# Later sends of the expert answers in a two-layer transformer kernel: a longer lag that is made up more slowly

## The chip, the cores and the metric

The kernel runs on one core of a Trainium2 chip. The metric is the device time of one execution in microseconds; the kernel before takes 362.78 us (median of 3 runs, 362.62 to 363.05). All stages of the two layers are one program: TensorE (PE), VectorE (DVE), ScalarE (ACT) and GpSimd (POOL) each work through their own list of instructions, SyncE (SP) issues most transfers, and semaphores tie the lists together.

## The reference, cut to what matters

The input is 8 sequences of 256 tokens with 128 features. Each of two layers has a mixing part and a feed-forward part, with a layer norm behind each. The change lies in the first layer's feed-forward part, a mixture of 8 experts of which each token uses 2:

```python
x2d = x.reshape(bs * slen, dim)
top_scores, token_idx, counts = _route(x2d, gate_w, E, top_k)        # the 2 best of 8 experts per token
routed_in = x2d[token_idx] * top_scores[:, None]                     # 4096 rows, sorted by expert
...
h = jax.nn.silu(xe @ w1[e]) * (xe @ w3[e])                           # 128 -> 352, for each expert
out = out + h @ w2[e]                                                # 352 -> 128
...
out = jnp.zeros((bs * slen, dim)).at[token_idx].add(routed_out)      # each token's two answers are added
```

What follows is a linear attention (second layer, mixing part) and a gated MLP with two hidden 512 x 512 layers.

## The kernel before, in words

**Routing.** While the first part of layer one runs, each token's row (128 features, its score, and the row of the answer that belongs to it) is scattered by GpSimd into a table `routed` in HBM, sorted by expert (`scatter`, line 467). Each expert's rows fill whole tiles of 128; there are at most 39 tiles (`SLOT_TILES`), of which the first 15 (`AHEAD`) are taken in two phases before all tokens are routed.

**The expert stage** runs over the 39 tiles. For tile t SyncE loads the 128 rows (`load_rows`, line 376), TensorE turns (transposes) them (line 1782), ScalarE and VectorE split them into a high and a low part, TensorE multiplies with w1 and w3 (lines 1617 to 1619), ScalarE and VectorE form the gated product (lines 746, 1321), TensorE turns it (1806), VectorE copies it (1328), TensorE multiplies with w2 (1817), and ScalarE writes the answer over the first 128 columns of the row tile (line 752) and counts it in the semaphore `mo["out"]`. TensorE's list is written out by tiles: in step t it turns tile t, does the first products of tile t-1, turns the product of t-3 and does the last product of t-4. So answer t-4 belongs to the step that turns tile t.

**The answers go out** by GpSimd (`store_answers(t)`, lines 562 to 569): it waits until a given number of answers is counted, and starts an indirect transfer of tile t's 128 answers to the table `answers` in HBM. The number is t + 1, plus a lag that shrinks with t (line 563). Between the stores from 14 on GpSimd prepares weights of later stages, one piece behind each store (`prepare`, lines 509 to 547). The stores of the first 15 tiles count in `mo["stored_ahead"]`, those of later tiles in one of three semaphores `mo_out`.

**Who waits for the stores** (SyncE, in this order of its program):

```python
for t in range(AHEAD, SLOT_TILES - FLY, FLY):      # t = 15, 18, 21, 24, ...; FLY = 3
    load_rows(t, FLY)
    if t == AHEAD + 2 * FLY:
        sp.wait_ge(mo["stored_ahead"], 16 * AHEAD)
        sp.dma_start(ff_h[1], A["ff_h"][:, FF_TILES:, :]).then_inc(ld["ff_h1"], 16)
```

The first 15 row tiles live in the buffer `xT_in`, and the second 1 MB of the MLP's hidden weights (`ff_h[1]`, line 412) is loaded into the same buffer. Its copy stands behind the load of tile 23 and ahead of the load of tile 24, and waits until all 15 stores have landed. A load of tile t itself waits until tile t-3 is turned. Row tiles from 15 on live in a ring of 11 rooms (`RING`), so the load of tile 26 and later ones wait also for the store of the tile 11 before. Behind tile 36's load SyncE waits for the stores up to tile 28, fetches the first tokens' answers (`load_answers`, line 405), and then loads tiles 37 and 38. ScalarE and VectorE split `ff_h[0]` and `ff_h[1]` in pieces of 128 x 512 between the tiles, those of `ff_h[1]` from the step of tile 27 on (lines 781, 1377).

Of the kernel before, what the change touches and what calls it, by code (L numbers as in the profile page):

```python
# [81 lines left out]
def alone(engine, carrier):  # L82

    engine.sem_inc(carrier, 1)
# [7 lines left out]
def wait(engine, semaphore, value):  # L92

    if not isinstance(value, int) or value > 0:
        engine.wait_ge(semaphore, value)


def build(nc, A, out):
# [5 lines left out]
    with ctx:  # L104
# [3 lines left out]
        def sems(prefix, names):  # L108
            return {n: ctx.enter_context(nc.semaphore(f"{prefix}_{n}")) for n in names.split()}
# [136 lines left out]
        def routed_row(t):  # L246
            return rows_ahead[:, t, :] if t < AHEAD else rows_in[:, (t - AHEAD) % RING, :]
# [73 lines left out]
        mo = sems("mo", "tr hi lo up act1 hid hid_tr hidT down out stored_ahead")  # L321
# [118 lines left out]
        def _(pool):  # L440
# [119 lines left out]
                    split_bout(n - 7)  # L560

            def store_answers(t):
                pool.wait_ge(mo["out"], t + 1 + max(0, 4 - t // 2))
                wait(pool, mo_out[t % FLY], 16 * ((t - AHEAD) // FLY))
                alone(pool, carrier["pool"])
                nc.gpsimd.indirect_dma_start(  # L566
                    answers[:, :], bass.IndirectOffsetOnAxis(ap=routed_row(t)[:, AT_DEST:AT_DEST + 1].bitcast(u32), axis=0),
                    routed_row(t)[:, 0:D], None).then_inc(mo["stored_ahead"] if t < AHEAD else mo_out[t % FLY], 16)
# [47 lines left out]
            for t in range(31):  # L616
                store_answers(t)
                if t >= AHEAD - 1:
                    prepare(t - AHEAD + 1)
            def attention_first():  # L620
                store_answers(31)
                answers_sum(0)
                store_answers(32)
                answers_sum(1)
                x2_root(0)
                store_answers(33)
                store_answers(34)
                x2_root(1)
                low_x2(0)
                store_answers(35)  # L630
                answers_sum(2)
                pool.wait_ge(wt["ff_lo"], 2 * FF_TILES)
                pool.memset(own_column, 0.0).then_inc(at["ones"], 1)
                pool.wait_ge(at["ones"], 1)
                for c in range(GROUP_HEADS):
                    last = pool.memset(own_column[:, c, c * HEAD_DIM:(c + 1) * HEAD_DIM], 1.0)
                last.then_inc(at["ones"], 1)
                store_answers(36)
                low_parts(0, 0)
                store_answers(37)  # L640
                low_x2(1)
                store_answers(38)
                low_parts(0, 1)
                x2_root(2)
                answers_sum(3)
                low_parts(1, 0)
                low_x2(2)
                x2_root(3)
                answers_sum(4)
# [1586 lines left out]
```

## Time and profile before

| What | Value |
|---|---|
| Timed runs before, median (lowest to highest) | 362.78 us (362.62 to 363.05) |
| Profiled execution, own time | 360.1 us |
| Its span, first to last instruction | 358.3 us |
| Mean granted TensorE clock | 0.983 |
| Busy share PE / PEld / DVE / ACT / POOL | 88% / 81% / 73% / 59% / 48% |
| Stores of answers (line 566) | 39, about 1.0 us of GpSimd each, first start 109.35, last 190.34 |

PE is the matrix products and PEld the weight loads that run beside them. A time in a row is counted from the start of the span. "idle before" in square brackets is how long the engine stood still in front of that instruction, and what ended it. A load's row on SPq is only its issue; when the data land is not in that row. The granted clock is a share of 2.4 GHz, so 0.50 is 1.2 GHz.

### The profile page before, as it was taken

The page shows a single profiled execution, that of the slowest core. Times are in us where ns is not written, and L with a number is a line of the kernel's source. Part 1 is how long each engine was busy: PE and PEld are TensorE (multiplying, and loading weights), DVE is VectorE, ACT ScalarE, POOL GpSimd, SP SyncE. Part 2 cuts the span into 40 slices and gives each one's busy share as a digit, 9 for nine tenths or more (in the row PEclk, how much of TensorE's full clock was granted, in tenths as well). Part 3 has the DMA queues.
Part 4 walks back from the last instruction along what each step waited for, and adds up shares of the span by engine and source line. Part 5 has one row for each costly group of instructions (what it writes and reads, how often), then busy time and mean ns, then how long its engine had stood idle before and what let it go on. Part 6 is the DMA issues. An engine that isn't in the chain of part 4 may idle for free.

```text
span 358.3 us, 8839 instructions
## 1 busy us (share of the span) xinstructions
PE 316.8 (88%) x2692; PEld 288.6 (81%) x2692; DVE 260.8 (73%) x865; ACT 209.9 (59%) x430; POOL 173.4 (48%) x237
## 2 busy tenths in 40 slices
PE   3799999975889999999957899999788999999990
PEld 1688989865869998998956688887678999999990
DVE  2558888876885588577873899978795777766831
ACT  2354777646534455554457698895567766867330
POOL 1014576864465648965677776664020434224200
PEclk9999999999899999999998999999999999999996
DMA  7990001121134515223303000000000000000001
GB/s 261 427 398 19 17 31 33 37 62 37 53 94 124 200 55 177 53 66 86 111 30 127 6 2 2 3 3 2 3 1 2 0 16 16 15 15 4 13 16 31
DMA packets 17034, 23.73 MB, mean 66 GB/s; under 512 B 3424, under 2 KB 14176, under 8 KB 16208
## 3 DMA queue, kind: packets, MB, share of 16 engines
q1 hardware_dynamic: 13712, 17.97, 15.5%
q0 software_dynamic: 2272, 4.69, 3.9%
q10 hardware_dynamic: 1008, 0.53, 0.5%
q8 instruction: 23, 0.38, 0.4%
q14 instruction: 19, 0.16, 0.1%
HBM read 17.45 MB, written 6.73 MB: 68 GB/s over the span
## 4 chain that ended last, share of the span: by engine, by line
PE 46%; DVE 15%; issue 8%; POOL 5%; ACT 3%; POOLq 0%; DVEq 0%; ACTq 0%
PE ps L1985 9%; PE ps L1986 8%; PE ps L1617 6%; PE ps L1817 4%; PE ps L1619 4%; PE ps L1618 4%; PE ps L2048 3%; PE ps L1806 2%; POOL sb_w_lo L587 2%; DVE sb_stage L1321 2%; PE ps L1945 1%; ACT sb_stage L746 1%; DVE sb_x_in L1507 1%; DVE sb_stage L1328 1%; DVE sb_rows_of L955 1%
## 5 line engine op out<-in xcount | busy, mean ns | idle before, releaser
L1985 PE MATMUL ps<-sb_w_hi,sb_fh_hi 128*128 128x256 f32 x256 | 61.0, 283 | 1.4 <-DVE sb_w_lo L925 0.7
L1986 PE MATMUL ps<-sb_w_lo,sb_fh_hi 128*128 128x256 f32 x256 | 59.7, 278 | 0.0
L1985 PEld LDWEIGHTS ps<-sb_w_hi,sb_fh_hi 128*128 128x128 f32 x256 | 48.2, 188 | 2.5 <-issue 1.1
L1986 PEld LDWEIGHTS ps<-sb_w_lo,sb_fh_hi 128*128 128x128 f32 x256 | 48.2, 188 | 0.0
L467 POOL DMA_INDIRECT routed<-sb_rows_of,sb_row x32 | 32.4, 1011 | 15.9 <-issue 10.2
L615 POOL TENSOR_TENSOR sb_w_lo<-sb_x_in,sb_w_hi 128x256 fp32r<-128x256 f32 x24 | 17.5, 756 | 35.4 <-DVE sb_w_hi L1553 35.4
L1617 PE MATMUL ps<-sb_w_hi,sb_rT_hi 128*128 x78 | 29.4, 377 | 5.3 <-ACT sb_stage L746 2.6
L1817 PE MATMUL ps<-sb_w,sb_stage 128*128 x234 | 33.0, 277 | 0.8 <-ACT sb_stage L752 0.8
L566 POOL DMA_INDIRECT answers<-sb_stage x24 | 25.0, 1040 | 12.7 <-issue 9.5
L1817 PEld LDWEIGHTS ps<-sb_w,sb_stage 128*128 128x128 f32 x234 | 29.2, 191 | 1.2 <-issue 1.0
L587 POOL TENSOR_TENSOR sb_w_lo<-sb_x_in,sb_w_hi 128x512 fp32r<-128x512 f32 x16 | 20.7, 1293 | 17.0 <-DVE sb_w_hi L1407 16.9
L1618 PE MATMUL ps<-sb_w_lo,sb_rT_hi 128*128 x78 | 25.6, 329 | 0.0
L1619 PE MATMUL ps<-sb_w_hi,sb_rT_lo 128*128 x78 | 25.6, 328 | 0.0
L1617 PE MATMUL ps<-sb_front_hi,sb_xT_hi 128*128 128x512 f32 (+1 forms) x64 | 22.8, 357 | 2.2 <-DVE sb_xT_lo L1224 2.2
L451 POOL TENSOR_TENSOR sb_veps_h<-sb_mv_h,sb_eps 128x2 f32<-128x2 f32 x16 | 4.9, 304 | 39.9 <-DVE sb_mv_h L938 34.4
L1617 PEld LDWEIGHTS ps<-sb_w_hi,sb_rT_hi 128*128 128x128 f32 x78 | 14.9, 192 | 10.3 <-issue 10.0
L746 ACT ACTIVATE sb_stage<-ps,sb_stage 128x352 f32<-128x352 f32 x24 | 13.3, 555 | 16.3 <-PE ps L1619 16.2
L1321 DVE SCALAR_TENSOR_TENSOR sb_stage<-ps,sb_stage 128x352 f32<-128x352 f32 x24 | 14.0, 584 | 12.0 <-ACT sb_stage L746 12.0
L849 ACT ACTIVATE sb_work<-ps,sb_ff_s 128x256 f32<-128x256 f32 x32 | 14.0, 474 | 14.9 <-PE ps L1986 14.8
L1328 DVE COPY sb_stage<-ps 128x384 f32<-128x384 f32 x39 | 21.4, 548 | 0.6 <-PE ps L1806 0.6
L1806 PE MATMUL ps<-sb_const,sb_stage 128*128 128x128 f32 x117 | 19.6, 277 | 2.1 <-DVE sb_stage L1328 2.1
L857 ACT ACTIVATE sb_xT_in<-ps,sb_ff_s 128x256 f32<-128x256 f32 x32 | 14.6, 475 | 11.4 <-PE ps L1986 8.9
(308 smaller groups left out, 1024.0 us busy)
## 6 DMA issues: line engine op xcount, KB each, us to landing
sb_stage<-in_w SPq DMA_DIRECT2D x2, 1408.0 KB, 13.3
sb_stage<-routed SPq DMA_DIRECT2D x24, 65.0 KB
sb_w<-in_w SPq DMA_DIRECT2D x1, 1536.0 KB, 17.9
sb_x_in<-in_x_tok SPq DMA_DIRECT2D x1, 1024.0 KB, 9.0
sb_x_in<-in_ff_h SPq DMA_DIRECT2D x1, 1024.0 KB
sb_xT_in<-in_ff_h SPq DMA_DIRECT2D x1, 1024.0 KB
sb_got_first<-answers SPq DMA_DIRECT2D x4, 256.0 KB, 3.5
sb_w<-answers SPq DMA_DIRECT2D x4, 256.0 KB, 3.6
```

Source lines behind the costliest of these rows:

```text
L467: nc.gpsimd.indirect_dma_start(routed[:, :], bass.IndirectOffsetOnAxis(ap=row[:, b, r:r + 1], axis=0), rows_of[:, b, r, :], None).then_inc ...
L566: nc.gpsimd.indirect_dma_start(answers[:, :], bass.IndirectOffsetOnAxis(ap=routed_row(t)[:, AT_DEST:AT_DEST + 1].bitcast(u32), axis=0), ro ...
L587: nc.gpsimd.tensor_tensor(st_lo[:, n, :], st[:, n, :], st_hi[:, n, :].bitcast(fp32), ALU.subtract).then_inc(at["st_lo"], 1)
L1321: V.scalar_tensor_tensor(hid[:, u % FLY, 0:HIDDEN], ps[:, 3 + u % 2, 0:HIDDEN], routed_row(u)[:, AT_SCORE:AT_SCORE + 1], act1[:, u % FLY, ...
L1328: V.tensor_copy(hidT[:, u % FLY, :], ps[:, 1, 0:HIDDEN_TILES * P]).then_inc(mo["hidT"], 1)
L1617: mm(dst, lhs[0], rhs[0], start=start, stop=False)
L1618: mm(dst, lhs[0], rhs[1], start=False, stop=False)
L1619: return mm(dst, lhs[1], rhs[0], start=False, stop=stop)
L1806: last = transpose(ps[:, 1, k * P:(k + 1) * P], hid[:, u % FLY, k * P:(k + 1) * P], ident)
L1817: last = mm(ps[:, 5, 0:D], hidT[:, u % FLY, k * P:(k + 1) * P], w2[:, e, k, :], start=k == 0, stop=k == HIDDEN_TILES - 1)
L1985: mm(dst, w_hi, x_hi, start=start, stop=False)
L1986: last = mm(dst, w_hi, x_lo, start=False, stop=stop and exact)
```

## The change

One line: the lag of a store behind its answer. Before, store t goes out once t + 1 + max(0, 4 - t // 2) answers are counted; now once t + 1 + max(0, 6 - t // 4) are. So the first store waits for 7 answers instead of 5, store 11 for 16 instead of 12, store 14 for 18 instead of 15, store 15 for 19 instead of 16, store 20 for 22 instead of 21; from store 24 on both wait for the tile's own answer alone.

```diff
             def store_answers(t):
-                pool.wait_ge(mo["out"], t + 1 + max(0, 4 - t // 2))
+                pool.wait_ge(mo["out"], t + 1 + max(0, 6 - t // 4))
                 wait(pool, mo_out[t % FLY], 16 * ((t - AHEAD) // FLY))
                 alone(pool, carrier["pool"])
                 nc.gpsimd.indirect_dma_start(
```

No engine's list of instructions differs between the two kernels. SyncE's list around the copy reads, in both (tile 23's load, the copy of `ff_h[1]` at L412 with its wait for the stores, and the loads of tiles 24, 25 and 26, where TENSOR_LOAD reads the rows' addresses):

```order
L376 DMA sb_stage<-routed 128x130
L412 DMA sb_xT_in<-in_ff_h 128x2048 [waits mo_stored_ahead]
L337 TENSOR_LOAD sb_start_t
L376 ISA [waits mo_tr]
L376 DMA sb_stage<-routed 128x130
L376 ISA [waits mo_tr]
L376 DMA sb_stage<-routed 128x130
L376 ISA [waits mo_stored0,mo_tr]
L376 DMA sb_stage<-routed 128x130
```

Nothing in it has moved; the semaphore `mo_stored_ahead` is what the changed waits of GpSimd feed.

## Rows read from the trace of the kernel before

**Rows 1.** Windows, expert stage (us; busy with instructions per engine; clock; DMA).

```profile
core 0: us, PE busy (x) PEld busy (x) DVE busy (x) ACT busy (x) POOL busy (x), PEclk, DMA share, GB/s
110.00:178.00 68.00, 66.02 (x472) 61.40 (x472) 49.42 (x112) 33.55 (x96) 46.05 (x52) 1.00 0.38 112
```

**Rows 2.** Timeline, TensorE: start, duration, instruction; turns of tiles 21, 24, 37.

```profile
135.13 0.27 PE L1782 MATMUL ps<-sb_const,sb_stage 128*128 128x128 f32 x1
135.18 0.42 PE L1617 MATMUL ps<-sb_w_hi,sb_rT_hi 128*128 x1
...
141.77 0.27 PE L1782 MATMUL ps<-sb_const,sb_stage 128*128 128x128 f32 x1
142.39 0.42 PE L1617 MATMUL ps<-sb_w_hi,sb_rT_hi 128*128 x1 [0.35 <-DVE sb_stage L1321]
...
172.41 0.27 PE L1782 MATMUL ps<-sb_const,sb_stage 128*128 128x128 f32 x1
```

**Rows 3.** Timeline, SyncE's issues: ff_h1, load of tile 24, load of tile 37.

```profile
134.19 0.34 SPq L412 DMA_DIRECT2D sb_xT_in<-in_ff_h  x1
135.57 0.33 SPq L376 DMA_DIRECT2D sb_stage<-routed  x1
...
167.89 0.34 SPq L376 DMA_DIRECT2D sb_stage<-routed  x1
```

**Rows 4.** Timeline, ScalarE: answers 14, 17 and 20.

```profile
130.82 0.28 ACT L752 ACTIVATE sb_xT_in<-ps 128x128 f32<-128x128 f32 x1 [0.44 <-PE ps L1817]
...
137.44 0.28 ACT L752 ACTIVATE sb_stage<-ps 128x128 f32<-128x128 f32 x1 [0.45 <-PE ps L1817]
...
144.66 0.28 ACT L752 ACTIVATE sb_stage<-ps 128x128 f32<-128x128 f32 x1 [0.44 <-PE ps L1817]
```

**Rows 5.** Timeline, GpSimd: store of tile 14, first sum of answers.

```profile
131.88 1.00 POOL L566 DMA_INDIRECT answers<-sb_xT_in  x1 [1.50 <-ACT sb_xT_in L752]
...
172.59 0.74 POOL L574 TENSOR_TENSOR sb_work<-sb_got_first 128x256 f32<-128x256 f32 x1
```

**Rows 6.** DMA issues by line: KB each, median us to landing.

```profile
sb_w<-in_w SPq DMA_DIRECT2D x1, 1536.0 KB, 17.9
...
sb_got_first<-answers SPq DMA_DIRECT2D x4, 256.0 KB, 3.5
...
routed<-sb_rows_of,sb_row POOLq DMA_INDIRECT x32, 2.4
...
sb_omega<-in_omega SPq DMA_DIRECT2D x1, 256.0 KB, 17.7
```

**Rows 7.** Timeline, SyncE at the program's start: omega.

```profile
7.67 0.47 SPq L358 DMA_DIRECT2D sb_omega<-in_omega  x1
```

**Rows 8.** Windows where the traffic of ff_h1 ends.

```profile
139.00:139.50 0.50, 0.50 (x7) 0.50 (x6) 0.01 (x1) 0.45 (x1) 0.49 (x1) 1.00 0.81 245
139.50:140.00 0.50, 0.50 (x7) 0.50 (x6) 0.50 (x2) 0.11 (x1) 0.48 (x1) 1.00 0.08 14
```

**Rows 9.** Timeline, TensorE: its two longest pauses after the start.

```profile
89.20 0.42 PE L1617 MATMUL ps<-sb_w_hi,sb_rT_hi 128*128 x1 [2.63 <-ACT sb_stage L746]
...
192.67 0.58 PE L1617 MATMUL ps<-sb_w_hi,sb_om_hi 128*128 128x256 f32 x1 [1.83 <-POOL sb_w_lo L587]
```

**Rows 10.** Windows of 8 us around these pauses.

```profile
88.00:96.00 8.00, 6.03 (x35) 5.66 (x35) 6.94 (x43) 3.95 (x11) 3.56 (x4) 0.79 0.15 44
192.00:200.00 8.00, 7.04 (x67) 6.36 (x67) 4.12 (x12) 4.90 (x11) 5.98 (x9) 0.79 0.42 135
```

**Rows 11.** Timeline, TensorE: products of a tile at either clock.

```profile
82.04 0.33 PE L1618 MATMUL ps<-sb_w_lo,sb_rT_hi 128*128 x1
82.20 0.32 PE L1619 MATMUL ps<-sb_w_hi,sb_rT_lo 128*128 x1
...
92.27 0.49 PE L1618 MATMUL ps<-sb_w_lo,sb_rT_hi 128*128 x1
92.56 0.49 PE L1619 MATMUL ps<-sb_w_hi,sb_rT_lo 128*128 x1
```

**Rows 12.** Windows, from store 19 to store 28.

```profile
143.45:163.75 20.30, 19.37 (x141) 17.86 (x138) 14.49 (x32) 10.67 (x30) 15.86 (x18) 1.00 0.22 58
```

## The prediction

> **What bounds the kernel now.** I read the windows by stage first, then the single rows of the four engines that meet where the answers are stored (TensorE, SyncE, ScalarE, GpSimd), and last the DMA and clock rows. The expert stage is bound by TensorE: from 110 to 178 us it is busy 66.02 of 68.00 us, at full clock [rows 1]. One tile takes 2.2 us there: from the turn of tile 21 (line 1782, 135.13) to that of tile 24 (141.77) are 6.64 us [rows 2]. GpSimd, which sends the answers, works 46.05 of the 68 us, so it has room. Two things hang on its stores through SyncE: the second half of the MLP weights (the 1 MB copy of line 412, ff_h1 below) goes into the buffer that the first fifteen tiles occupied and waits until all fifteen are stored, and the loads of the row tiles from 24 on stand behind that copy in SyncE's program.
>
> Before, this wait is almost free. The copy is issued at 134.19, the load of tile 24 at 135.57 [rows 3], which is 0.17 us after its own trigger, the end of tile 21's turn (135.13 + 0.27). TensorE turns tile 24 at 141.77 with no wait for a DMA, and the next product starts at 142.39, after 0.35 us of waiting for VectorE [rows 2].
>
> **The change, part by part.** No instruction is added, removed or moved; only the number of answers changes that each store waits for. With t // 4 instead of t // 2 the store of tile t waits for 2 to 4 more answers up to tile 11, 3 more for tiles 12 to 15, 2 more for 16 to 19, 1 more for 20 to 23, and the same from 24 on.
>
> Stores 0 to 13 go two to four tiles later. Behind them on GpSimd stand only other stores, and only the count of fifteen waits for them: no cost by itself. A gain would need an engine that waits for a DMA in this stretch, and TensorE, which sets the pace, idles 1.98 of 68 us in all. Value taken: 0.
>
> Store 14, the last one that ff_h1 waits for. Before, it needs 15 answers: answer 14 ends at 130.82 + 0.28 = 131.10 [rows 4] and the store starts 0.78 us later, at 131.88 [rows 5]. After, it needs 14 + 1 + 3 = 18 answers, thus answer 17, which ends at 137.44 + 0.28 = 137.72 [rows 4]. So it starts at 138.5, 6.6 us later. GpSimd is free then: store 13 hangs on answer 16, one tile earlier, and no preparation of weights stands before store 14.
>
> SyncE. From the start of store 14 to the copy are 134.19 - 131.88 = 2.31 us [rows 3, 5], so ff_h1 goes out at 140.8. The load of tile 24 follows it 1.38 us later in the trace, of which part may be its own trigger, and no sooner than the 0.34 us that issuing the copy takes [rows 3]: between 141.2 and 142.2. TensorE wants the data, not the issue, at 141.77. A stall is certain; its size is the question.
>
> When does tile 24 land? From below: as a transfer that has the queue to itself. The scatters of the same rows land 2.4 us after issue [rows 6], so from 143.6 to 144.6. From above: behind the 1 MB that stands before it in SyncE's queue. At the start of the program the 256 KB of omega, issued at 7.67 behind the 1536 KB of w2, need 17.7 us, nearly the 17.9 us of w2 itself, while 256 KB of answers alone land in 3.5 us [rows 6, 7]. So I take the queue to keep the order of issue. Before, the traffic of ff_h1 with load 24 in it ends at 139.5, where the DMA share falls from 0.81 to 0.08 [rows 8], 5.3 us after the issue of ff_h1. After: 140.8 + 5.2 = 146.0.
>
> The Trainium skill, "DMA: Bandwidth & Descriptors", section "Queues, rings and completion order", says that data descriptors carry no barrier and that completion is not first in, first out per issuing engine. Taken by itself that would let load 24 pass the copy, and the stall would be that of the lower bound. The omega row shows no such passing, so it is the first rival, with the smaller chance.
>
> So TensorE turns tile 24 at 146.0 instead of 141.77. The product behind it can follow 0.05 us later, as 135.18 follows 135.13, and it stood at 142.39 [rows 2]: the stage loses 146.05 - 142.39 = 3.7 us. The 0.35 us for VectorE vanishes inside it.
>
> The clock. TensorE then idles 3.9 us. The two longest pauses of TensorE in the trace, past the first 30 us, are 2.63 us before 89.20 and 1.83 us before 192.67 [rows 9]. Around each the granted clock falls from 2.4 to 1.2 GHz: the mean of the 8 us from 88 and of the 8 us from 192 is 0.79 [rows 10], so (1 - 0.79) x 8 / 0.5 = 3.4 us at half clock. There the products of a tile follow each other every 0.29 us (92.27 to 92.56) instead of 0.16 (82.04 to 82.20) [rows 11], so 3.4 us lose 3.4 x (1 - 0.16 / 0.29) = 1.5 us. Bounds: 0 if the clock holds or falls only inside the pause, 3.0 if the spell lasts twice as long. Value taken: 1.5, what both pauses show.
>
> Loads after tile 24 are triggered by turns that now come 3.7 us later, or by stores 15 to 17; these start by 145 (answer 19 and the preparations between them), land 2.4 us later, and free tiles 26 to 28, which are turned from 150 on. Cost 0. ScalarE reads ff_h1 first in the step of tile 27, later than tile 24, which lands behind it. Cost 0.
>
> GpSimd after store 14. Its weight preparations come later too. Store 18 now waits for answer 20, at 144.66 + 0.28 before the shift [rows 4], so it starts at 145.7 and store 19 about 2.2 us later, at 147.9. From there to store 28 GpSimd has 15.86 us of work in 18 instructions [rows 12], with some 0.1 us between two about 17.7: store 28 starts at 165.6 plus the shift, where it stood at 163.75, so 1.9 us later than the stage. SyncE waits for it before it fetches the first answers and, behind those, loads tile 37, issued at 167.89 [rows 3] and turned at 172.41 [rows 2]: slack 172.41 - 167.89 - 2.4 = 2.1 us. GpSimd adds the first answers at 172.59 [rows 5], two tiles of its own stores later. Cost 0, barely; bound 0.7 if the queue adds some tenths to either.
>
> **Sum.** 3.7 + 1.5 = 5.2 us. The profiled execution took 360.1 us (span 358.3, and 1.8 around it); with the term it is 365.3. The median of the timed runs is 362.78, 2.7 us above the profiled one, and I carry that over: 362.8 + 5.2 = 368.0 us.
>
> **Rivals.**
> First: the load passes the copy. TensorE goes on at 143.6 to 144.6, so it loses 1.3 to 2.3 us, with 0 to 1.5 for the clock: 364.1 to 366.6. For it: the 2.4 us of a lone transfer; against it: omega behind w2.
> Second: a longer slow spell, up to 3.0 us, and 0.7 for the tail: 3.7 + 3.0 + 0.7 = 7.4, so 370.2. For it: work and pause alternate more closely here than at 89.20. Moving all later work by 5 us also moves the pause at 192.67, after which the clock may fall twice or not at all, another 1.5 either way.
> Third, on the other side: no stall. If load 24 were issued before 141.77 - 2.4 = 139.4 and did not queue behind the copy, tile 24 would be there in time, and the later weight work of GpSimd could take the 0.35 us wait for VectorE with it: 362.4, by one mechanism, a count of fifteen that is full early enough. Against it: answer 17 ends at 137.72, and 0.8 and 2.3 us lie between it and the copy alone; they would have to halve.
> Fourth: the stall comes but is made up later, 362.8. GpSimd has room, and a late engine catches up where another sets the pace; against it: TensorE sets it here, and every later step hangs on its tiles.
>
> **How the numbers follow.** Forecast (366.6 to 369.6): 0.66. First rival: 0.17. Second: 0.11. Third and fourth together: 0.06. The range 364.8 to 370.2 takes the forecast, most of the first rival and the second up to its price. A measurement of this kernel can tell 0.2%, 0.7 us, from no change: slower 0.94, the same 0.03, faster 0.03.
>
> **What would show it.** Store 14 at 138.5; ff_h1 issued at 140.8 and load 24 by 142.2; TensorE idle for about 4 us in front of the turn of tile 24, with every tile before it at its old time; slices at 0.50 granted clock right behind; and a shift near 5 us that stays constant to the end. It is wrong if tile 24 is turned near 142, if the shift grows or shrinks after 178, or if the clock stays at 1.00 after the pause.

## The result, and the profile after

The changed kernel takes 367.45 us (median of 10 runs, 364.99 to 369.53); the kernel before, run beside it, takes 361.01 us (358.36 to 363.05). The ratio is 1.0181, with a 95% interval of 1.0133 to 1.0229: the change costs 6.5 us, between 4.8 and 8.3. The profiled execution took 367.11 us, with a span of 365.2 where before had 358.3, and a mean clock of 0.974 instead of 0.983. The ratios here and below leave out single executions in a slower state (372.07 us of the changed kernel, 516.56, 364.00 and 366.17 of e1, e4 and e12, and 516.94 of before), which the medians of the experiments include.

The timeline of the changed kernel shows the whole step. Columns are the start in us, the duration, the engine and line, the operation, and in brackets how long the engine stood idle before it and what ended that.

```profile
137.79 0.28 ACT L752 ACTIVATE sb_stage<-ps 128x128 f32<-128x128 f32 x1 [0.44 <-PE ps L1817]
138.86 0.96 POOL L566 DMA_INDIRECT answers<-sb_xT_in  x1 [1.05 <-ACT sb_stage L752]
141.12 0.34 SPq L412 DMA_DIRECT2D sb_xT_in<-in_ff_h  x1
142.34 0.33 SPq L376 DMA_DIRECT2D sb_stage<-routed  x1
146.75 0.48 PE L1782 MATMUL ps<-sb_const,sb_stage 128*128 128x128 f32 x1 [4.48 <-DMA sb_stage<-routed]
147.40 0.66 PE L1617 MATMUL ps<-sb_w_hi,sb_rT_hi 128*128 x1 [0.18 <-issue]
```

Read downwards: answer 17 is ready, store 14 starts, the copy of ff_h1 is issued, the load of tile 24 behind it, and TensorE turns tile 24 after an idle time of 4.48 us that the load ended. Before, the same five stood at 137.44, 131.88, 134.19, 135.57 and 141.77, with no idle time for a DMA [rows 2 to 5]. The load's row is only its issue; that its data came late is seen in the bracket of the row at 146.75.

The windows of the changed kernel (start and end, length, busy time and count by engine, granted clock, DMA share, GB/s) show the clock around this pause:

```profile
144.00:145.00 1.00, 0.00 (x0) 0.00 (x0) 0.00 (x0) 0.00 (x0) 0.85 (x2) 0.86 0.99 418
145.00:151.50 6.50, 4.58 (x18) 4.22 (x19) 1.34 (x3) 0.85 (x3) 2.25 (x2) 0.50 0.31 99
151.50:153.00 1.50, 1.50 (x12) 1.48 (x12) 0.29 (x1) 0.82 (x3) 0.42 (x1) 0.99 0.10 23
```

In the first window only GpSimd works, and the DMA engines are full with ff_h1 (0.99). The clock begins to fall inside the pause (0.86 in the microsecond from 144), is 0.50, which is 1.2 GHz, from 145 to 151.5, and is back after that: some 6.8 us at half clock (0.28 + 6.5 + 0.03), about 2 of them inside the pause. Before, it was 1.00 through the stage [rows 1].

The waits of the changed kernel (engine and line, what it waited for, the total in us, times, longest) name the same two places, SyncE ahead of the copy and TensorE ahead of tile 24:

```profile
SPq L412 <- DMA answers<-sb_xT_in: 7.3, 1, 7.3
...
PE ps L1782 <- DMA sb_stage<-routed: 4.5, 1, 4.5
```

Before, SyncE waited 0.7 us at line 412, and TensorE waited only once for a row tile, 0.3 us for one of the first 15.

From tile 28 on the delay stays. The timeline of the changed kernel at its end of the stage and behind it:

```profile
181.80 0.27 PE L1782 MATMUL ps<-sb_const,sb_stage 128*128 128x128 f32 x1
...
199.49 0.58 PE L1617 MATMUL ps<-sb_w_hi,sb_om_hi 128*128 128x256 f32 x1 [1.83 <-POOL sb_w_lo L587]
```

The last tile is turned at 181.80 instead of 174.83, and the later pause that stood in front of 192.67 [rows 9] stands in front of 199.49. The shift is 7.0 us at the one and 6.8 at the other, and the span ends 6.9 later; that pause has its old length of 1.83 us. Nothing behind the expert stage was gained or lost.

**How the profiles of the experiments are compared.** The expert stage does not begin at the same moment in each profile: tile 12 is turned at 114.72 before and between 113.0 and 117.3 in the others, though the difference is there, within 0.2 us, at the turn of tile 4 already (91.72 before), ahead of the first store, up to which none of the kernels differs from before. So a shift of a turn is given as its time minus that of before, minus the same difference at tile 12 (the offset). For the changed kernel the offset is 0.31, and tiles 24, 28 and 38 are late by 4.67, 6.61 and 6.66 us. The table puts the answers of all kernels together; times are medians, and the ratio is to the runs of before in the same series (median 361.07 for the first four experiments, 361.16 for the next four, 360.56 for the last four).

| kernel | time, us | ratio, 95% interval | offset | tile 24 | tile 28 | tile 38 |
|---|---|---|---|---|---|---|
| the changed kernel | 367.45 | 1.0181 (1.0133 to 1.0229) | 0.31 | 4.67 | 6.61 | 6.66 |
| e1: late from tile 15 on | 361.06 | 1.0000 (0.9958 to 1.0041) | 0.03 | -0.06 | -0.26 | 0.95 |
| e2: only store 14 late | 365.23 | 1.0123 (1.0058 to 1.0188) | -0.37 | 4.08 | 5.79 | 5.63 |
| e3: store 14 on 17 answers | 365.99 | 1.0126 (1.0071 to 1.0182) | 2.53 | 3.54 | 5.97 | 5.84 |
| e4: store 14 on 16 answers | 360.40 | 0.9997 (0.9958 to 1.0036) | -0.08 | 1.12 | 1.20 | 1.14 |
| e5: copy behind load 25 | 362.58 | 1.0047 (1.0012 to 1.0083) | 2.01 | 0.03 | 3.30 | 3.27 |
| e6: copy in four pieces | 363.65 | 1.0084 (1.0042 to 1.0127) | -1.65 | 2.60 | 4.17 | 5.02 |
| e7: busy in the pause | 367.34 | 1.0173 (1.0133 to 1.0214) | 1.54 | 4.61 | 4.75 | 6.58 |
| e8: no lag at all | 360.92 | 0.9994 (0.9958 to 1.0031) | 1.84 | 0.03 | 0.08 | 0.07 |
| e9: store 14 late, busy | 363.18 | 1.0087 (1.0047 to 1.0126) | 0.04 | 4.17 | 4.33 | 4.48 |
| e10: only store 14 late, again | 365.02 | 1.0114 (1.0061 to 1.0166) | -1.74 | 4.25 | 6.57 | 6.62 |
| e11: busy, last rows first | 366.38 | 1.0112 (1.0056 to 1.0168) | 1.66 | 4.58 | 4.70 | 4.73 |
| e12: copy on ScalarE's queue | 362.27 | 1.0034 (0.9998 to 1.0070) | -0.08 | 0.1 | 1.94 | 1.96 |

### The profile page after: what moved, and what is told of

It reads as the page before. It is cut to its first block, busy times and chain, and to the rows that moved or that the text cites. A ratio compares the mean times of both kernels' runs of the same rounds, so it can differ in the third digit from the quotient of the medians.

```text
span 365.2 us, 8839 instructions
## 1 busy us (share of the span) xinstructions
PE 319.2 (87%) x2692; PEld 290.7 (80%) x2692; DVE 260.5 (71%) x865; ACT 209.9 (57%) x430; POOL 172.9 (47%) x237
## 4 chain that ended last, share of the span: by engine, by line
PE 47%; DVE 13%; issue 8%; POOL 5%; ACT 2%; DMA 2%; SPq 0%; POOLq 0%; DVEq 0%; ACTq 0%
PE ps L1985 8%; PE ps L1986 8%; PE ps L1617 6%; PE ps L1817 5%; PE ps L1619 4%; PE ps L1618 4%; PE ps L2048 3%; PE ps L1806 3%; POOL sb_w_lo L587 2%; PE ps L1945 1%; DMA sb_stage<-routed 1%; DVE sb_x_in L1507 1%; DVE sb_stage L1321 1%; DVE sb_rows_of L955 1%; PE ps L1782 1%
## 5 line engine op out<-in xcount | busy, mean ns | idle before, releaser
L566 POOL DMA_INDIRECT answers<-sb_xT_in x15 | 14.5, 964 | 18.3 <-ACT sb_xT_in L752 14.2
```

The costliest lines, as they stand in the source:

```text
L566: nc.gpsimd.indirect_dma_start(answers[:, :], bass.IndirectOffsetOnAxis(ap=routed_row(t)[:, AT_DEST:AT_DEST + 1].bitcast(u32), axis=0), ro ...
```

## The experiments

The theory: of 24 changed waits one matters, that of store 14. It delays the copy of ff_h1, the load of tile 24 lands behind this 1 MB, TensorE waits, and its clock falls. The rivals: that the late stores as such cost the time, that it is the wait in SyncE's program and not the transfer ahead of the load, and that the clock plays no part.

### Which of the changed waits costs the time: e1, e2, e10, e8

e1 keeps the old lag up to tile 14 and the new one behind it. e2 does the reverse: the old lag everywhere, and store 14 alone waits for 18 answers. e10 is e2 once more, beside later experiments. e8 has no lag.

```diff
-                pool.wait_ge(mo["out"], t + 1 + max(0, 6 - t // 4))
# e1
+                pool.wait_ge(mo["out"], t + 1 + max(0, 6 - t // 4 if t >= AHEAD else 4 - t // 2))
# e2 and e10
+                pool.wait_ge(mo["out"], t + 1 + (3 if t == AHEAD - 1 else max(0, 4 - t // 2)))
# e8
+                pool.wait_ge(mo["out"], t + 1)
```

> The stores of tiles 0 to 14 keep the lag of the kernel before, those of 15 to 23 have the longer lag. Theory (the copy of ff_h1 waits for store 14, and the load of tile 24 stands behind the copy): store 14 starts near 131.9 again, the copy near 134.2, tile 24 is turned near 141.8 to 142.1, no pause; time within 0.3 us of the kernel before. Rival (the later weight work of GpSimd and the later stores of the ring, 15 to 23, cost the time): most of the 6.5 us stays, at least 4 us slower than before.

> The kernel before with one store changed: store 14 waits for 18 answers as in the changed kernel. Theory: the whole loss comes back, the copy goes out near 141, TensorE pauses 4 to 4.7 us in front of the turn of tile 24, the clock falls behind it, 6 to 7 us slower than before. Rival (it is the sum of all later stores and of the weight work behind them): less than 3 us slower, since 23 stores keep their old number.

> The kernel before without any lag: each store waits for its own answer alone. Theory (a store is waited for only through the copy, which is late by 0.2 us at most before): within 0.3 us of the kernel before. Rival (the lag helps the stage, by keeping the stores off the loads and the first copy): 1 us slower or more.

> The kernel with only store 14 late once more, beside the one whose pause is filled. Theory: 4.2 us of wait and 1.5 us of half clock, 5 to 6 us slower than before. Rival (the other 22 late stores carry part of the 6.5 us): 4.5 us or less.

The timeline of e1, the copy and the turn of tile 24:

```profile
134.03 0.34 SPq L412 DMA_DIRECT2D sb_xT_in<-in_ff_h  x1
141.74 0.27 PE L1782 MATMUL ps<-sb_const,sb_stage 128*128 128x128 f32 x1
```

The same two of e2:

```profile
140.33 0.34 SPq L412 DMA_DIRECT2D sb_xT_in<-in_ff_h  x1
145.48 0.33 PE L1782 MATMUL ps<-sb_const,sb_stage 128*128 128x128 f32 x1 [3.92 <-DMA sb_stage<-routed]
```

With the nine late stores from 15 to 23 the copy goes out as before, tile 24 has no wait, and the time is the same within 0.4%. With store 14 alone the copy goes out 6.5 us later (140.33 + 0.37 - 134.19 [rows 3]) and the pause is there; its two series cost 4.4 us (2.1 to 6.8) and 4.1 (2.2 to 6.0). So the wait of store 14 is enough, and the late stores behind it cost nothing that the times of e1 show. Its one profile is 0.95 us late at tile 38, without a wait for a DMA at any turn; where that comes from was not followed. Whether the late stores add something to store 14 stays open: the changed kernel's 6.5 us is higher, but the intervals overlap, and the two profiles of the one kernel differ by as much as there is to find, 5.63 at tile 38 in e2 and 6.62 in e10, against 6.66. What differs between these two is the clock behind the pause. The windows of e2 and of e10:

```profile
145.00:153.00 8.00, 7.11 (x39) 6.84 (x40) 2.88 (x7) 2.28 (x7) 7.44 (x6) 0.79 0.21 60
144.00:152.00 8.00, 7.55 (x37) 7.17 (x38) 2.46 (x6) 2.29 (x7) 7.43 (x7) 0.63 0.20 59
```

The first is 3.4 us at half clock, the second 5.9, behind a pause of 3.92 us in both. No lag at all (e8) makes no difference within 0.4%, so the old lag neither gained nor cost anything that shows.

### How many answers the store may wait for: e3, e4

```diff
-                pool.wait_ge(mo["out"], t + 1 + max(0, 6 - t // 4))
# e3: 17 answers, e4: 1 in place of 2, 16 answers
+                pool.wait_ge(mo["out"], t + 1 + (2 if t == AHEAD - 1 else max(0, 4 - t // 2)))
```

> The kernel before with store 14 on 17 answers instead of 15. Theory: answer 16 ends at 135.6, store 14 starts at 136.4, the copy goes out at 138.7 (2.3 us later), tile 24 lands 5.6 us after that as in the changed kernel, at 144.3; the product behind its turn, at 142.39 before, moves by 2.0 us; if the clock falls after a pause of 2.3 us another 1.5 to 2: 2.0 to 4.0 us slower. Rival (a load takes 2.4 us whatever stands before it in the queue): tile 24 lands at 142.5, under 0.5 us slower and no fall of the clock.

> The kernel before with store 14 on 16 answers instead of 15. Theory: answer 15 ends at 133.2, store 14 starts at 134.0, the copy goes out at 136.3, tile 24 lands at 141.9 and the product at 142.39 can stay where it is: within 0.4 us of the kernel before, so the cost begins between 16 and 17 answers. Rival (each tile of lag costs, some 6.5 / 3 a tile): 2 us slower.

The timeline of e4, the copy, the turn of tile 24 and the product behind it:

```profile
136.16 0.34 SPq L412 DMA_DIRECT2D sb_xT_in<-in_ff_h  x1
142.81 0.33 PE L1782 MATMUL ps<-sb_const,sb_stage 128*128 128x128 f32 x1 [0.92 <-DMA sb_stage<-routed]
143.47 0.43 PE L1617 MATMUL ps<-sb_w_hi,sb_rT_hi 128*128 x1 [0.33 <-issue]
```

A window of e4 behind this turn:

```profile
142.00:146.00 4.00, 2.86 (x20) 2.65 (x21) 2.60 (x7) 1.29 (x5) 3.80 (x4) 1.00 0.21 56
```

At 16 answers the wait for the load begins to show (0.92 us), the clock holds at 1.00 behind it, and the time is unchanged within 0.4%: the 1.1 us by which tile 38 is late are made up behind the stage, for the span (358.3, as before) ends with no delay. There the half clock that before has from 192 to 196 (0.57) comes earlier, from 188 to 192 (0.65); that this is the cause was not tested. The timeline of e3:

```profile
138.96 1.00 POOL L566 DMA_INDIRECT answers<-sb_xT_in  x1 [5.92 <-ACT sb_stage L752]
142.17 0.34 SPq L412 DMA_DIRECT2D sb_xT_in<-in_ff_h  x1
147.84 0.48 PE L1782 MATMUL ps<-sb_const,sb_stage 128*128 128x128 f32 x1 [3.31 <-DMA sb_stage<-routed]
```

From store 14 to the copy are 3.2 us here, not the 2.3 of before [rows 3, 5], so tile 24 is late by 3.54 us instead of the expected 2.5 (144.3 against 141.77), and the kernel loses 4.5 us (2.6 to 6.6). Why the store took 0.9 us more was not found. The order holds (15 answers nothing, 16 a trace, 17 and 18 a loss); the size for 17 missed.

### What holds the load back: e5, e6, e12

All three keep every late store. In e5 SyncE loads tiles 24 and 25 ahead of the copy. In e6 the copy goes as four pieces of 256 KB, with a load between two. In e12 ScalarE issues the copy on its own queue.

```diff
# e5, in SyncE's loop
+                if t == AHEAD + 3 * FLY:
+                    load_rows(t, 2)
                     sp.wait_ge(mo["stored_ahead"], 16 * AHEAD)
                     sp.dma_start(ff_h[1], A["ff_h"][:, FF_TILES:, :]).then_inc(ld["ff_h1"], 16)
+                    load_rows(t + 2, 1)
...
# e6, in the same place
+                    for k in range(FF_TILES):
+                        sp.dma_start(ff_h[1][:, k, :], A["ff_h"][:, FF_TILES + k, :]).then_inc(ff_piece[k][0], 16)
+                        if k < FLY:
+                            load_rows(t + k, 1)
...
# e12, on ScalarE, and the two lines removed from SyncE
+                if t == 23:
+                    act.wait_ge(mo["stored_ahead"], 16 * AHEAD)
+                    act.dma_start(ff_h[1], A["ff_h"][:, FF_TILES:, :]).then_inc(ld["ff_h1"], 16)
```

> The changed kernel, all its late stores kept, but the copy of ff_h1 with its wait stands behind the load of tile 25 in SyncE's program instead of ahead of the load of tile 24. Theory (nothing but the place behind this wait makes the stores' lateness cost anything): loads 24 and 25 go out near 135.6 and 137.7 as before the change, the copy near 141.1, load 26 behind it lands near 146.7 where it is wanted at 146.5 to 146.8; no pause above 0.5 us, the clock stays at 1.00 there, time 0 to 0.7 us above the kernel before. Rival (late stores or late weight work of GpSimd cost time by themselves, or the copy in this place disturbs the stage wherever it stands): 3 us slower or more.

> The changed kernel with the 1 MB copy cut into four pieces of 256 KB: piece 1 stands ahead of load 24, piece 2 ahead of load 25, and so on; the wait stays ahead of piece 1, and each split on ScalarE waits for its own piece. Theory (most of the pause is the time that load 24 stands behind 1 MB in the queue): load 24 goes out at 142.3 as in the changed kernel, but lands near 144.4 instead of 146.7; the pause shrinks from 4.5 to about 2.2 us, and the loss to 2.2 us without a fall of the clock, 4.2 with one. Rival (the pause is the issue alone; what stands in the queue before it does not matter): pause and loss as in the changed kernel, 4.5 and 6.5 us.

> The changed kernel with the copy of ff_h1 and its wait on ScalarE's queue, behind answer 19, so that nothing on SyncE stands behind either. Theory (the place in SyncE's program and queue is the cause): copy near 142.7, loads 24 and 25 near 135.6 and 137.7, tile 24 turned near 142; tiles 26 and 27 may wait up to 1.5 us, since stores 15 and 16, which free their rooms, share the engines with the copy; 0 to 2 us slower than before. Rival (the 1 MB at that time harms whoever issues it): 4 us slower or more.

The timeline of e6, first piece, load of tile 24, its turn:

```profile
139.07 0.34 SPq L412 DMA_DIRECT2D sb_xT_in<-in_ff_h  x1
139.90 0.33 SPq L377 DMA_DIRECT2D sb_stage<-routed  x1
142.72 0.33 PE L1786 MATMUL ps<-sb_const,sb_stage 128*128 128x128 f32 x1 [2.48 <-DMA sb_stage<-routed]
```

With 256 KB ahead of it tile 24 is turned 2.8 us after the load's issue, not 4.4, and the pause is 2.48 us instead of 4.48. So what stands ahead of the load counts, beside the wait in the program. The loss falls to 3.0 us (1.5 to 4.6), below the interval of the changed kernel. The clock falls behind the shorter pause too (0.79 in the 8 us from 142), and for that case 4.2 us were expected, which the interval still holds.

In e5 tile 24 is in time. What comes next is not. The timeline of e5: the copy, store 15, the load of tile 26, which needs the room that store 15 empties, and the turn of tile 26:

```profile
142.81 0.34 SPq L411 DMA_DIRECT2D sb_xT_in<-in_ff_h  x1
142.97 1.01 POOL L568 DMA_INDIRECT answers<-sb_stage  x1 [1.04 <-ACT sb_stage L754]
148.18 0.33 SPq L376 DMA_DIRECT2D sb_stage<-routed  x1
149.94 0.33 PE L1784 MATMUL ps<-sb_const,sb_stage 128*128 128x128 f32 x1 [1.43 <-DMA sb_stage<-routed]
```

Store 15 needs 5.2 us to land, where stores take 2.4 in the median; the copy issued 0.16 us ahead of it lands in 4.9. They go by different queues. The loss falls to 1.7 us (0.4 to 3.0), and the expected 0 to 0.7 missed: it reckoned with the landing of load 26 behind the copy, and left out that this load waits for store 15. The profile is the slowest of the six runs of e5 (364.64 us), and the clock has a part in it. The windows of e5 and of e12 behind the turn of tile 26:

```profile
149.00:157.00 8.00, 6.74 (x37) 6.47 (x38) 2.71 (x7) 2.32 (x7) 7.48 (x6) 0.79 0.26 68
147.00:155.00 8.00, 6.74 (x48) 6.27 (x49) 3.17 (x9) 3.34 (x9) 7.46 (x6) 1.00 0.24 62
```

Behind a pause of 1.43 us in e5 the clock falls, behind one of 1.44 in e12 it holds, and tile 28 is late by 3.30 and 1.94 us. e12 shows the same delay with the roles changed, the copy on ScalarE's queue and the load of tile 26 on SyncE's:

```profile
142.00 0.33 ACTq L782 DMA_DIRECT2D sb_xT_in<-in_ff_h  x1
143.40 0.33 SPq L376 DMA_DIRECT2D sb_stage<-routed  x1
147.93 0.33 PE L1781 MATMUL ps<-sb_const,sb_stage 128*128 128x128 f32 x1 [1.44 <-DMA sb_stage<-routed]
```

Tiles 24 and 25, loaded ahead of the copy, are in time; tile 26, issued 1.4 us behind it on another queue, ends TensorE's wait 4.5 us after its issue, where row loads take 2.2 in the median of the changed kernel. What is left of the loss is 1.2 us (-0.1 to 2.5). So it is not the order of one queue alone: a small transfer that starts while the 1 MB is under way lands about when the 1 MB does or up to 0.9 us behind it, on another queue as well. The Trainium skill, "DMA: Bandwidth & Descriptors", section "Queues, rings and completion order", says that a transfer's count in its semaphore is a write that lands only after every earlier write of the same DMA engine, across its queues; the 5.2 and 4.5 us agree with that, and no run here separates it from a mere sharing of the engines.

### What the clock costs, and what becomes of it: e7, e9, e11

e7 is the changed kernel with 36 products in bf16 that nobody reads, put ahead of the turn of tile 24; they fill 4.1 us of the pause. e9 puts them into e2. e11 is e7 with the loads of tiles 37 and 38 moved ahead of the wait for store 28 and the fetches of the answers.

```diff
# e7, e9, e11, TensorE ahead of step 24
+                if t == 24:
+                    for _ in range(36):
+                        mm(ps[:, 7, 0:INNER], ones_bf[:, :], conv_b3[:, :], start=True, stop=True)
...
# e11, SyncE
             load_rows(SLOT_TILES - FLY, 1)
+            load_rows(SLOT_TILES - 2, 1)
+            load_rows(SLOT_TILES - 1, 1)
             for j in range(FLY):
                 sp.wait_ge(mo_out[j], 16 * len(range(AHEAD + j, FIRST_END, FLY)))
             load_answers(0)
-            load_rows(SLOT_TILES - 2, 1)
             load_answers(1)
-            load_rows(SLOT_TILES - 1, 1)
```

> The changed kernel, with 36 products of 128 x 256 (bf16, their result is not used) on TensorE ahead of the turn of tile 24, some 3.9 us of work that fill the pause. Theory (the loss is 4.7 us of waiting and 1.8 to 2 us of half clock behind it): the wait ends at the same time, the clock stays at 1.00 behind it, the turns from tile 25 on stand 4.7 us after those of the kernel before instead of 6.5; about 4.7 us slower than before. Rival (the clock falls whatever TensorE does, or the 1.9 us come from refilling the other engines): 6.5 us as in the changed kernel.

> Only store 14 late (18 answers), and the 36 products that fill the pause ahead of tile 24; the other stores, and so GpSimd's weight work, keep their place. Theory (three terms: the wait, the half clock behind it, and a late store 28 at the end where the half clock does not hide it): the wait of 4.2 us stays, the half clock is gone, and store 28 is on time here, so the turns of tiles 25 to 38 all stand 4.0 to 4.6 us after those of the kernel before; 1 to 2 us faster than the same kernel without the products. Rival (filling the pause gains nothing, the loss is the same 5.5 to 6.5 us with and without it, whatever store 28 does): no difference to that kernel.

> The changed kernel with the pause filled and the loads of tiles 37 and 38 put ahead of the first two fetches of answers, so that they do not wait for store 28. Theory (in the filled kernel tile 38 was 1.8 us late because its load stood behind the wait for store 28 and the fetches): no wait for a DMA at tile 38, its turn 4.7 us after that of the kernel before like tiles 25 to 37; 4.7 to 5.2 us slower, 1 us or more better than the filled kernel alone. Rival (the end of the stage is late by the answers' sums, not by the rows): 6 us slower as before.

A window of e7 around the pause:

```profile
142.00:150.00 8.00, 7.19 (x60) 6.29 (x59) 2.75 (x7) 1.27 (x4) 5.60 (x6) 1.00 0.56 182
```

The timeline of e7 at tile 24, and at the end of the stage:

```profile
147.92 0.33 PE L1782 MATMUL ps<-sb_const,sb_stage 128*128 128x128 f32 x1 [0.48 <-DMA sb_stage<-routed]
...
177.70 0.34 SPq L376 DMA_DIRECT2D sb_stage<-routed  x1
...
182.95 0.33 PE L1782 MATMUL ps<-sb_const,sb_stage 128*128 128x128 f32 x1 [1.22 <-DMA sb_stage<-routed]
```

The clock stays at 1.00, tile 24 comes no earlier (4.61), and tile 28 is late by 4.75 instead of 6.61: the half clock of the changed kernel is worth 1.9 us at that point. But tile 38 waits 1.22 us for its load and is late by 6.58, so the gain is gone and the time is 6.2 us above before (4.8 to 7.7). The load of tile 38 stands behind SyncE's wait for store 28 and between two fetches of 256 KB, and takes 5.2 us from issue to turn.

In e9, where the stores behind 14 keep their old lag, SyncE fetches the first answers at 171.10 instead of 175.00 (2.4 us earlier, offsets taken out), and the gain stays. The timeline of e9, turns of tiles 24 and 38:

```profile
145.98 0.33 PE L1782 MATMUL ps<-sb_const,sb_stage 128*128 128x128 f32 x1
...
179.35 0.27 PE L1782 MATMUL ps<-sb_const,sb_stage 128*128 128x128 f32 x1
```

Tile 38 is late by 4.48, where e10 has 6.62 and e2 5.63 without the extra products. The times, 3.1 us (1.7 to 4.5) against 4.1 (2.2 to 6.0), do not separate by themselves. In e11 tile 38 has no wait and is late by 4.73, as expected: the loads' place behind the wait for store 28 and the fetches was what undid the gain in e7. The time is 4.0 us (2.0 to 6.1) above before, which agrees with that, but the interval overlaps e7's, so the trace shows the gain and the times do not. Nor do they separate e11 from e9. The windows from 180 to 212, behind the stage, show another difference. That of e11:

```profile
180.00:212.00 32.00, 26.98 (x239) 23.68 (x237) 21.78 (x65) 20.99 (x44) 25.06 (x36) 0.89 0.17 53
```

And that of e9:

```profile
180.00:212.00 32.00, 24.35 (x240) 20.78 (x240) 22.43 (x68) 21.59 (x44) 24.13 (x35) 1.00 0.15 46
```

The clock fell in the next stage in e11 (0.89, which is 32 x 0.11 / 0.5 = 7 us at half clock) and not in e9 (1.00), where before has 3.4 us at half clock behind the pause at 192.67 [rows 10]. That a moved pause meets the clock otherwise was a part of the second rival; one profile of each is not enough to say what decides it. What it is worth can be read from the spans: with the offset taken out e9 ends 3.5 us late (361.8 - 358.3 - 0.04), 1.0 less than at tile 38, and e8, whose clock is 1.00 from 180 to 212 too, ends 0.9 early (359.2 - 358.3 - 1.84), though its tile 38 is on time. This points to about 1 us of a single profile that hangs on the clock of the next stage, and not on the stores. None of these kernels is faster than the one before.

## Why the prediction was right, and where it was not

The predicted time of 368.0 us and the measured 367.45 lie close, but that closeness is luck in part, as two errors cancel. The difference was underestimated, 5.2 us against 6.5 (4.8 to 8.3), and the prediction started from a median of before of 362.78, where the ten runs now give 361.01. By its own steps, with the offset of 0.31 taken out:

- **Stores 0 to 13, cost 0: right.** Tiles 13 to 23 are turned at the old distance (0.2 to 0.4 us later, the offset), and e8 shows less lag there at no cost.
- **Store 14 at 138.5, the copy at 140.8, load 24 between 141.2 and 142.2: right.** The rows stand at 138.55, 140.81 and 142.03.
- **Load 24 lands behind the copy at 146.0: right in kind, 0.4 us short.** The turn is at 146.44, 4.4 us after the load's issue, and the copy landed 5.2 after its own. (The 5.3 us that the prediction read from its rows went into its sum as 5.2; that is 0.1 of the 0.4.) The first rival, a load that passes the copy, falls: e6 shows that less in front brings it earlier. The reason, "I take the queue to keep the order of issue", was too narrow: e5 and e12 show the same delay across queues, and the omega row could not tell an order from a mere sharing, as 2 x 1408 and 1536 KB were issued in the 3 us before it (line 353 from 4.65, line 354 at 5.74).
- **"The stage loses 3.7 us": mis-sized, 4.7.** The next product was to follow 0.05 us behind the turn, as in the running stage. It follows 0.65 behind, 147.40 - 146.75. That is not the clock's doing, though the turn ran at half clock and took 0.48: e4, at a clock of 1.00, has 0.66 (143.47 - 142.81) behind a pause of 0.92 us. So the overlap of turn and product that the prediction took from 135.13 is absent behind a wait; in 0.33 us of the gap in e4 the profile shows nothing that is waited for, and the cause stays open. These 0.6 and the 0.4 of the landing make the missing 1.0.
- **The clock, 1.5 us: 1.9.** The shift grows from 4.67 at tile 24 to 6.61 at tile 28, and e7, with the clock held, removes just that. The prediction took 3.4 us at half clock from two pauses. Here the spell lasted twice as long, 6.8 us, which was the second rival's condition; but it began inside the pause, and only the stretch from the turn at 146.75 to about 151.5 cost anything. With the prediction's own factor that gives (151.5 - 146.75) x 0.45 = 2.1. The Trainium skill, "TensorE: Matmul & The Clock Gate", section "HAM oscillation — how this bites in real kernels", puts such a loss at the throttled time by (1 - 1.2 / 2.4), which gives an estimate of 2.4 for the same stretch; the measured growth is 1.9, less than that. In e2, where the spell of 3.4 us came behind the turn, the growth from tile 24 to 28 is 1.7 (5.79 - 4.08), as by that estimate.
- **Copies and loads behind tile 24, cost 0: right in the sum, wrong in the reason.** Store 15, counted at 2.4 us, took at most 5.4 in the changed kernel (141.30 to the issue of load 26 at 146.72). It was hidden by the pause; e5, where the pause is gone, shows it as a wait.
- **GpSimd and the tail, cost 0, bound 0.7: right here, by a cover that the prediction did not name.** Store 28 starts at 172.97, 9.2 us later than before, so 2.3 later than the stage; 1.9 was worked out. Tile 38 has no wait, and the whole stage is late by 6.6 us by then. As soon as 1.9 of these are won back, in e7, 1.22 us of wait appear, above the bound. They come at tile 38, while the prediction worked out the slack of tile 37 with a lone 2.4 us; the load of tile 38 stands between two fetches and takes 5.2.
- **Nothing is made up later: right.** The shift is constant from tile 28 to the end, and the third and the fourth rival fall. The second came in by its condition, a spell twice as long, but not by its price (1.9 instead of 3.0), with the tail's 0.7 absent.

The terms as measured are 4.7 + 1.9 = 6.6 us, against 6.5 in the times.

## What to carry to other kernels

Before a wait is loosened or tightened, follow its count into every program that hangs on it, and there to what stands behind the waiting instruction: here one of 24 changed waits held a 1 MB copy, and behind the copy stood the rows that TensorE needed next. A large transfer with a wait of its own belongs behind the small loads that the bounding engine needs soon, and small transfers that start while it runs are to be counted at its landing time, on another queue too. A cost that reads as zero may be zero only because an earlier loss covers it, so take the loss away (as e7 did) before calling it free. And two profiles of one program can differ by 1 us here (e2 and e10), so a term of that size needs more than one.

## What the runs showed of the hardware that was not expected

- Transfers of 64 KB that start during a 1 MB copy land about when the copy does, also on another queue: 5.2 us (e5) and at most 5.4 (changed kernel) for a store on GpSimd's queue beside a copy on SyncE's, at most 4.5 for a load on SyncE's beside a copy on ScalarE's (e12), with 2.2 to 2.4 in the median.
- The clock can fall inside a pause: in the changed kernel it was 0.86 in the microsecond from 144, before any instruction of TensorE came, so that the first turn ran at 0.48 us. In e2 and e10, one program with the same pause of 3.92 us, the first turn took 0.33 us and 0.48, and 3.4 and 5.9 us at half clock lie in the windows shown above.
- The length of a pause alone does not tell whether the clock falls: it fell behind 1.43 us (e5) and held behind 1.44 (e12) and 0.92 (e4). 36 products that nobody reads, put into the pause, kept it at 1.00 (e7, e9).
- The stage's start differs by 4 us between single profiles of kernels that are alike up to the turn of tile 4, where the difference is already there (113.0 to 117.3 at tile 12), against an effect of 6.5. Only differences inside one profile could be read to some tenths.
